# Four-layer attention and feed-forward kernel: reordered norms, scores and output halves in layer 0's attention

### What is the reference?

```python
x = x + _L0_xattn_ref(_layernorm(x), ctx_1024, ctx_1024, mask, Wq, Wk, Wv, Wo, bo)
x = x + _L0_ffn_ref(_layernorm(x), Wr, br, W1, b1, W2, b2, gamma, beta)

def _L0_xattn_ref(q, k, v, mask, Wq, Wk, Wv, Wo, bo):      # 16 heads of 64
    qh, kh, vh = heads_split(q @ Wq), heads_split(k @ Wk), heads_split(v @ Wv)
    dots = jnp.einsum('bhid,bhjd->bhij', qh, kh) * 64 ** -0.5
    dots = jnp.where(mask[:, None, :, :], mask_value, dots)
    attn = jax.nn.softmax(dots, axis=-1)
    out = jnp.einsum('bhij,bhjd->bhid', attn, vh)
    return out.transpose(0, 2, 1, 3).reshape(b, n, h * d) @ Wo + bo
```

### Which lines change?

In layer 0's attention only the first two chunks' rows are normed, and only the first chunk's turned, ahead of the loop. The turns of chunks 1 to 3 are done in the first rounds of pairs 0, 2 and 4, in bank `Y0`, and the splits of context chunks 1 to 3 in rounds 1 to 3. The first scores, their maxima, shifts and exponentials are issued ahead of the loop, after four of the first pair's twelve projections. In the loop, the norm of a finished pair is turned in the second round instead of at the end of the first; ScalarE does the copies of the output's high half ahead of the next pair's projection copies, and the exponentials between the first and second of those copies; VectorE makes the output's low half ahead of the sums. In layer 0's feed-forward stage, gamma and beta are loaded from ScalarE's queue, and GpSimd adds beta to `x` first, then splits the first weights, then clears the accumulator.

```diff
             router_sync(sp, r, w["f0_wr"], w["f0_br"])
-            sp.dma_start(gamma[:, :], w["f0_gamma"].partition_broadcast(128)).then_inc(s["affine"], 16)
-            sp.dma_start(beta[:, :], w["f0_beta"].partition_broadcast(128)).then_inc(s["affine"], 16)
             load_expert_weights(sp, m.sem, m.raw, w["f0_w"], E)
...
         def _(pool):
-            pool.memset(m.acc[:, :], 0.0).then_inc(m.sem["zeroed"], 1)
-            split_weights_lo(pool, m.sem, m.w_hi, m.w_lo, m.raw, 0, 0)
             pool.wait_ge(s["affine"], 32)
...
             pool.tensor_tensor(x, x, beta[:, :].unsqueeze(1).to_broadcast([128, B, D]), ALU.add).then_inc(s["x_beta"], 1)
+            split_weights_lo(pool, m.sem, m.w_hi, m.w_lo, m.raw, 0, 0)
+            pool.memset(m.acc[:, :], 0.0).then_inc(m.sem["zeroed"], 1)
             dense_gpsimd(pool, m, E)
...
         def _(act):
+            act.dma_start(beta[:, :], w["f0_beta"].partition_broadcast(128)).then_inc(s["affine"], 16)
+            act.dma_start(gamma[:, :], w["f0_gamma"].partition_broadcast(128)).then_inc(s["affine"], 16)
             router_scalar(act, r, "pair_bias")
...
+        TURN_AT, USED_FROM = (0, 2, 4), (1, 3, 5)
+
         def chunk(a, c):
...
             weights_lo(2)
-            norm_power_gpsimd(pool, g, n, 2)
-            norm_power_gpsimd(pool, g, n, 3)
             weights_lo(3)
-            for c in range(1, NCH):
-                context_lo(c)
             pool.wait_ge(s["consts"], 64)
...
                     normalize(R)
+                if 1 <= R < NCH:
+                    context_lo(R)
+                if R % PAIR_RUNS == 0 and R // PAIR_RUNS + 1 in TURN_AT[1:]:
+                    norm_power_gpsimd(pool, g, n, TURN_AT.index(R // PAIR_RUNS + 1) + 1)
                 pair, r = divmod(R - PAIR_RUNS, PAIR_RUNS)
...
-                    pe.wait_ge(s["proj_out"], pair * GROUPS + 8)
+                    pe.wait_ge(s["proj_out"], pair * GROUPS + (8 if pair else 4))
+                if R == 2:
+                    pe.wait_ge(s["proj_out"], 8)
                 hide = mask[:, (2 * pair + q) * S:(2 * pair + q + 1) * S].unsqueeze(1).to_broadcast([128, UG, S])
...
                 project(0, m)
-            norm_turn_tensor(pe, g, n, g.rows, bank(g, 1), 1)
+            pe.wait_ge(s["ident_b"], 1)
+            pe.wait_ge(s["masked"], 1)
+            scores(0)
             for m in range(4, 8):
                 project(0, m)
-            norm_turn_tensor(pe, g, n, g.rows, bank(g, 2), 2)
             pe.wait_ge(s["w_lo_vo"], 1)
...
                 project(0, m)
-            norm_turn_tensor(pe, g, n, g.rows, bank(g, 3), 3)
-            pe.wait_ge(s["ident_b"], 1)
-            pe.wait_ge(s["masked"], 1)
             pe.wait_ge(s["w_lo_vo"], 2)
-            pe.wait_ge(s["c_lo"], NCH)
-            pe.wait_ge(n.sem["lo"], NCH)
             for R in range(RUNS + 5):
...
                 done = pair - 1
-                if R < RUNS:
+                if 0 < R < RUNS:
                     scores(R)
+                if r == 0 and pair in TURN_AT:
+                    c = TURN_AT.index(pair) + 1
+                    if pair:
+                        pe.wait_ge(s["added"], pair - 1)
+                    norm_turn_tensor(pe, g, n, g.rows, bank(g, Y0), c)
+                if r == 0 and pair in USED_FROM:
+                    pe.wait_ge(s["c_lo"], USED_FROM.index(pair) + 2)
+                    pe.wait_ge(n.sem["lo"], USED_FROM.index(pair) + 2)
                 if r == 2 and 0 <= done:
...
                     weigh(R - 2)
+                if r == 1 and 0 <= done - 1:
+                    if pair in TURN_AT:
+                        pe.wait_ge(n.sem["lo"], TURN_AT.index(pair) + 2)
+                    norm_turn_tensor(pe, g, e, g.rows, bank(g, Y0), done - 1)
                 if pair < PAIRS - 1:
...
                     turn_y(done)
-                if r == 0 and 0 <= done - 1:
-                    norm_turn_tensor(pe, g, e, g.rows, bank(g, Y0), done - 1)
                 if R == RUNS + 1:
...
             read_out(0, 1)
-            read_out(0, 2)
-            context_hi(1)
-            norm_rows_scalar(act, n, g.x, g.rows, 2)
-            read_out(0, 3)
-            norm_hi_scalar(act, g, n, bank(g, 1), 1)
-            read_out(0, 4)
-            context_hi(2)
-            read_out(0, 5)
-            norm_rows_scalar(act, n, g.x, g.rows, 3)
-            read_out(0, 6)
-            context_hi(3)
-            read_out(0, 7)
-            norm_hi_scalar(act, g, n, bank(g, 2), 2)
-            for m in range(8, GROUPS):
+            for m in range(2, 6):
                 read_out(0, m)
-            norm_hi_scalar(act, g, n, bank(g, 3), 3)
+            exponentials(0)
+            for m in range(6, GROUPS):
+                read_out(0, m)
             act.wait_ge(s["bo"], 16)
...
                 done = pair - 1
-                if pair < PAIRS - 1:
-                    for m in groups_in(r)[:2]:
-                        read_out(pair + 1, m)
-                if R < RUNS:
-                    exponentials(R)
                 if r == 2 and 0 <= done:
...
                     out_hi(R - 2)
+                if r == 0 and pair in TURN_AT:
+                    norm_hi_scalar(act, g, n, bank(g, Y0), TURN_AT.index(pair) + 1)
+                if r == 1 and 0 <= done - 1:
+                    norm_hi_scalar(act, g, e, bank(g, Y0), done - 1)
+                if 1 <= R < NCH:
+                    context_hi(R)
+                if pair < PAIRS - 1:
+                    read_out(pair + 1, groups_in(r)[0])
+                if 0 < R < RUNS:
+                    exponentials(R)
+                if pair < PAIRS - 1:
+                    read_out(pair + 1, groups_in(r)[1])
                 if 0 <= R - 1 < RUNS:
...
                     read_out(pair + 1, groups_in(r)[2])
+                if r == 3 and pair + 1 in TURN_AT:
+                    norm_rows_scalar(act, n, g.x, g.rows, TURN_AT.index(pair + 1) + 1)
                 if r == 0 and 0 <= done - 1:
                     norm_rows_scalar(act, e, g.x, g.rows, done - 1)
-                    norm_hi_scalar(act, g, e, bank(g, Y0), done - 1)
                 if R == RUNS + 1:
...
             norm_rows_vector(dve, n, g.x, g.rows, 1)
-            stats(2)
             dve.wait_ge(s["mask"], 16)
             dve.tensor_scalar(mask[:, :], mask_words[:, :].bitcast(U8), MASKED, None, ALU.mult).then_inc(s["masked"], 1)
-            norm_rows_vector(dve, n, g.x, g.rows, 2)
-            stats(3)
-            norm_lo_vector(dve, g, n, bank(g, 1), 1)
-            norm_rows_vector(dve, n, g.x, g.rows, 3)
-            norm_lo_vector(dve, g, n, bank(g, 2), 2)
-            norm_lo_vector(dve, g, n, bank(g, 3), 3)
+            largest(0)
+            shift(0)
             for R in range(RUNS + 5):
...
                 done = pair - 1
-                if R < RUNS:
+                if 0 < R < RUNS:
                     largest(R)
...
                     norm_rows_vector(dve, e, g.x, g.rows, done - 1)
+                if 0 <= R - 2 < RUNS:
+                    out_lo(R - 2)
+                if r == 0 and pair in TURN_AT:
+                    norm_lo_vector(dve, g, n, bank(g, Y0), TURN_AT.index(pair) + 1)
+                if r == 1 and 0 <= done - 1:
+                    norm_lo_vector(dve, g, e, bank(g, Y0), done - 1)
                 if R < RUNS:
...
                     invert(R)
-                if 0 <= R - 2 < RUNS:
-                    out_lo(R - 2)
-                if r == 0 and 0 <= done - 1:
-                    norm_lo_vector(dve, g, e, bank(g, Y0), done - 1)
+                if r == 0 and pair + 1 in TURN_AT:
+                    stats(TURN_AT.index(pair + 1) + 1)
+                if r == 2 and pair + 1 in TURN_AT:
+                    norm_rows_vector(dve, n, g.x, g.rows, TURN_AT.index(pair + 1) + 1)
                 if r == 3 and 0 <= done:
```

### What did one profiled run look like?

One profiled execution on the slowest core, in us unless ns is written; L12 is line 12 of the kernel. 1 busy time (PEld: TensorE's weight loads), 2 busy tenths in 40 slices (PEclk: granted clock), 3 DMA queues, 4 the chain that ended last, 5 costly groups with the idle time before them and its releaser, 6 DMA issues. The chain is left out here.

```text
span 1411.9 us, 22000 instructions
## 1 busy us (share of the span) xinstructions
PE 1187.0 (84%) x7643; PEld 845.9 (60%) x7681; DVE 908.1 (64%) x1764; ACT 684.4 (48%) x1235; POOL 419.0 (30%) x447
## 2 busy tenths in 40 slices
PE   4888888758999973999967977996699999979967
PEld 3677777646777752444445544564476677636655
DVE  5665555637888888322257884565588888845656
ACT  4555555425777841322225643453255555445525
POOL 4222222213333331000013552563123223135621
PEclk9999999967999995999958997897699999969968
DMA  4000000000000000000000000001000000000001
GB/s 143 1 1 1 1 1 1 1 25 28 28 29 16 0 1 10 0 1 1 1 17 12 17 17 3 1 3 36 13 17 32 16 16 1 0 12 2 2 16 30
DMA packets 16600, 19.58 MB, mean 14 GB/s; under 512 B 6784, under 2 KB 12800, under 8 KB 16512
## 3 DMA queue, kind: packets, MB, share of 16 engines
q1 hardware_dynamic: 15936, 16.32, 4.0%
q10 hardware_dynamic: 576, 2.10, 0.4%
HBM read 17.36 MB, written 1.05 MB: 13 GB/s over the span
## 5 line engine op out<-in xcount | busy, mean ns | idle before, releaser
L988 DVE TENSOR_TENSOR f_h_lo<-f_h,f_h_hi 128x512 fp32r<-128x512 f32 x128 | 124.5, 973 | 22.0 <-ACT f_h_hi L921 18.8
L623 DVE TENSOR_TENSOR f_h_lo<-f_h,f_h_hi 128x512 fp32r<-128x512 f32 x144 | 118.6, 863 | 26.2 <-ACT f_h_hi L602 25.9
L1802 DVE TENSOR_REDUCE a_top<-psum 128x8 f32<-128x1024 f32 x64 | 78.4, 1224 | 85.7 <-PE psum L1565 85.7
L913 ACT ACTIVATE f_silu<-psum 128x512 f32<-128x512 f32 x128 | 76.0, 594 | 88.3 <-PE psum L69 88.3
L593 ACT ACTIVATE f_h<-psum,f_bias 128x512 f32<-128x512 f32 x144 | 97.7, 687 | 40.2 <-PE psum L69 39.8
L1968 POOL TENSOR_TENSOR a_probs<-a_probs,a_rden 128x1024 f32<-128x1024 f32 x32 | 60.7, 1896 | 189.0 <-DVE a_rden L2245 189.0
L67 PE MATMUL psum<-f_h_hi,f_w_hi 128*128 128x512 f32 (+1 forms) x272 | 109.5, 402 | 5.6 <-DVE f_h_lo L988 5.0
L981 DVE TENSOR_TENSOR f_h<-f_silu,psum 128x512 f32<-128x512 f32 x128 | 87.4, 683 | 35.6 <-ACT f_silu L913 34.1
L68 PE MATMUL psum<-f_h_lo,f_w_hi 128*128 128x512 f32 (+1 forms) x272 | 106.6, 392 | 0.0
L69 PE MATMUL psum<-f_h_hi,f_w_lo 128*128 128x512 f32 (+1 forms) x272 | 106.2, 390 | 0.0
L1695 ACT ACTIVATE a_probs_t<-psum 128x1024 f32<-128x1024 f32 x64 | 65.5, 1023 | 78.7 <-PE psum L1581 78.7
(11 more groups left out here) (308 smaller groups left out, 3129.6 us busy)
## 6 DMA issues: line engine op xcount, KB each, us to landing
f_raw<-in_f_w SPq DMA_DIRECT2D x9, 514.5 KB, 3.6
f_raw<-in_f_w SPq DMA_DIRECT2D x8, 544.0 KB, 3.4
a_qk<-in_a_w ACTq DMA_DIRECT2D x4, 512.0 KB, 7.6
f_raw<-in_f_w SPq DMA_DIRECT2D x8, 192.0 KB, 2.3
x_rows<-in_x SPq DMA_DIRECT2D x4, 256.0 KB, 9.9
ctxt<-in_ctx_t SPq DMA_DIRECT2D x4, 256.0 KB, 9.4
out_x<-x_rows SPq DMA_DIRECT2D x1, 1024.0 KB, 5.1
a_probs_t<-in_pick_expert SPq DMA_DIRECT2D x1, 512.0 KB, 3.6
```

Source lines behind the costliest of these rows:

```text
L623: dve.tensor_tensor(m.h_lo[q][:, h], m.h[q][:, h], m.h_hi[q][:, h].bitcast(F32), ALU.subtract).then_inc(s[f"h_lo{q}"], 1)
L988: dve.tensor_tensor(m.h_lo[q][0:size, h], m.h[q][0:size, h], m.h_hi[q][0:size, h].bitcast(F32), ALU.subtract).then_inc(s[f"h_lo{q}"], 1)
```

### How fast was the old version?

| what | value |
|---|---|
| median of 3 runs | 1401.12 us (1399.97 to 1408.11) |
| the profiled execution's own time | 1413.72 us |
| its span in the profile | 1411.9 us |
| mean granted TensorE clock in it | 0.897 |

### What was expected?

The prediction took layer 0's attention to be bound by TensorE and its two longest waits in the pair loop. Its terms, 25 + 3.4 + 2.5 = 31 us, took 1401 to 1370 us, range 1349 to 1391.

### Did it help?

Run time went down by 2.9%.

| what | before | after |
|---|---|---|
| median (4 runs each) | 1400.87 us (1399.97 to 1408.11) | 1361.81 us (1360.66 to 1363.58) |
| profiled execution, its own time | 1413.72 us | 1363.58 us |
| its span | 1411.9 us | 1361.8 us |
| mean granted TensorE clock in it | 0.897 | 0.909 |

The ratio of the times is 0.9711, with a 95% interval of 0.9677 to 0.9745: 39.1 us less. Executions of the kernel before scatter from 1400 to 1414 us, the longer ones at a lower listed clock (0.906 down to 0.897), and the profiled one is the longest, so the two traces differ by 50.1 us where the medians differ by 39.1.

A forecast was written before the change was run, and what follows sets the result against it.

The forecast's parts named there:

- its two waits: TensorE's waits in the pair loop: for the normed rows, 19.6 us in 7, and VectorE's low output half, 12.3 in 16.
- The loop's gain of 25 us, clock included: Layer 0's attention loop: removing both waits gains 25 us, after allowing for output projection, norm pieces and context splits there.
- the lower rate of matmuls (about 30 us): Second reading: 224 matmuls at clock 0.89 against 263 earlier at 1.00; 200 us of loop would shrink about 30 us.
- Its yardstick: The loop's early rate, 263 matmuls between 60 and 90 us at granted clock 1.00, before the pair norms begin.
- The shorter start, 3.4 us: Ahead of the loop, waits of 1.70 and 1.66 us behind copies and norms should go, 3.4 us.
- Beta's add, 2.5 us: Feed-forward: a router comparison's 3.3 us excess is the cost of GpSimd's add beside it; moved earlier, 2.5 us goes.
- The way to the other side: Turns and output halves ahead of ScalarE's projection copies stall TensorE, 42 us, ending near 1412 us; chance of slower 0.04.

### Why was the prediction right, and where its terms were off?

The prediction was 1370 us, 1349 to 1391; the kernel took 1361.8 us, and the mechanism was the predicted one. That the sum came within 8 us is in part luck: its largest term was 12 to 18 us too small, and the two small ones together too large. The main cause is the new order of the loop in layer 0's attention. With the later turn of the pair norm and the earlier output halves alone, and nothing else of the change, the kernel took 1365.2 us on a chip where the kernel before took 1408.7 and the whole change 1363.2: 43.4 of 45.4 us.

**TensorE bounds the loop, and its two waits lie on its path: right.** TensorE's listed waits from the end of the start to the end of the attention add up to about 44 us before and 17 us after. Neither order suffices. With the later turn alone the kernel took 1389.6 us against 1402.9, and the waits for the output's low half rose from 12.3 to 19.4 us. With the earlier halves alone it took 1390.0 us, and the wait for the normed rows stayed at 21.9 us.

**The loop's gain of 25 us, clock included: too small.** This is the term that was mis-sized: it measured 43.4 us on that chip, or about 37 us if the 2.0 us of the rest are taken off the 39.1 us of the main result. The prediction took the waits (31.9 us) and the lower rate of matmuls (about 30 us) for two readings of the same time. They are partly two costs. In the trace of before, a wait in the first round of a pair is followed by work at half the clock:

```profile
125.89 1.09 PE L2041 MATMUL psum<-a_probs_t,a_v 128*64 128x128 f32 x16 [0.47 <-DVE a_o_lo L2250]
...
129.92 0.28 PE L69 MATMUL psum<-x_hi,a_w_lo 128*128 128x256 f32 x1
...
132.98 0.69 PE L213 MATMUL psum<-ident,norm_rows 128*128 128x128 f32 x2 [2.78 <-ACT norm_rows L204]
133.46 1.06 PE L2011 MATMUL psum<-a_mask,ident_b 128*128 128x512 bf16 x2
134.45 2.08 PE L2016 MATMUL psum<-a_qk 64*128 64x128 f32 x16
136.47 1.97 PE L2041 MATMUL psum<-a_probs_t,a_v 128*64 128x128 f32 x16
```

The stretch of 2 us from 134 us (length, busy us of PE, PEld, DVE, ACT and POOL with their instructions, granted clock, DMA share, GB/s):

```profile
134.00:136.00 2.00, 2.00 (x16) 1.55 (x16) 0.42 (x1) 0.09 (x1) 0.13 (x1) 0.50 0.03 8
```

The 16 weighing matmuls take 1.97 us there and 1.09 us in the round before. When 24 extra matmuls filled that wait, the wait as long as ever, the granted clock stayed at 1.00 and the kernel took 1397.6 us against 1402.9. So the clock was worth 5.3 us by the medians, and 14.3 us between the two profiled spans (1411.9 and 1397.6), where the time from pair to pair fell from 34.2 to 31.4 us; the profiled execution of before, 1413.7 us, is the longest of all, and no other one was traced. The clock is thus a part of the gain and not most of it. In the traces the 26 us less waiting and these 14 us make about 41 of the 46.8 us by which the attention ends earlier. The Trainium skill, "TensorE: Matmul & The Clock Gate", section "HAM oscillation — how this bites in real kernels", describes a loop whose wait in every tile lets the clock fall again each time. The trace agrees, with a wait for ScalarE's rows in place of the wait for a transfer there: six stretches at 0.50 come once a pair, and in the loop's full pairs they vanish with the wait or with work in it.

Two more things made the term small. Its yardstick, the stretch from 60 to 90 us with 263 matmuls, had waits of its own (2.6 us); with both orders a stretch holds 291. And its 31.9 us of waits left out those of the output projection behind the same low half, which the new order removes too:

```profile
PE psum L67 <- DVE a_o_lo L2250: 6.2, 8, 1.4
```

**The shorter start, 3.4 us: it came, and was handed back.** TensorE reaches the second pair's projections at 37.1 us instead of 40.7. Not all of these 3.6 us are the change's: with the two orders alone, whose start is that of the kernel before, it was 38.7 us, and with the whole change on the same chip 35.8, 2.9 us earlier. But the chunks' norms now run inside the loop: successive pairs then take 27.5, 28.2, 27.5 and 26.8 us, against 26.8 us each with the two orders alone, 2.8 us more in all. At the end of the attention the whole change is only 0.4 us ahead of the two orders (263.0 and 263.4 us).

**Beta's add, 2.5 us: the cost moved as predicted, the gain is not shown.** The router comparison, which the prediction took to be held up by GpSimd's add of beta, fell from 3.55 to 0.29 us. The add now holds up a copy of five columns (3.28 us instead of 0.17), after which TensorE waits only 0.5 us for the first weights. In return the router starts 2.6 us later after the attention's end, because its bias is first used 5.2 us after its issue instead of 2.6 us; beta and gamma are now loaded from ScalarE's queue at the same time. From the attention's end the first gates come 0.7 us earlier. With the start's 0.4 us taken from the 2.0 us that the whole change has over the two orders alone, about 1.6 us are left for this stage, within the scatter of the executions (1364.7 to 1367.6 and 1361.2 to 1365.3 us).

**The way to the other side, late copies on ScalarE that stall TensorE 1.5 us in 28 rounds: it did not happen.** In the trace after, TensorE's listed waits in the loop hold none for the projections' copies. What came new behind ScalarE is 3.8 us in 7 waits for the copies of the turned probabilities.

### What carries over to other kernels?

When an engine that bounds a loop waits for two others, reorder for both waits at once and judge them together: with one gone the other stays or grows. Here each alone took 1.1% off and both 3.1%; whether they give more than their sum is open. A repeated wait of TensorE can cost its own length and also the half clock in the work after it, so look at the granted clock behind the wait, and add the two where it falls. Work moved out of a start into a full loop pays its time there; look at the stage's end, not at its start, for what is left.

### What did the runs show of the hardware that was not expected?

- A wait of 2.8 us with nothing on TensorE was followed by 6 to 7 us of work at a granted clock of 0.50 in four pairs one after the other, and by about 3 us in the pair before them; with 24 matmuls in the wait the clock stayed at 1.00 in all five.
- A 4 KB load from the sync queue was in use 5.2 us after its issue, against 2.6 us before, once two 64 KB broadcast loads were issued from ScalarE's queue at the same time. It was 5.0 to 5.2 us in the three traces with these loads there and 2.6 us in the five without. The Trainium skill, "DMA: Bandwidth & Descriptors", section "Issuing engines are not separate DMA queues", says that loads of all issuing engines interleave on the same DMA engines; the trace agrees, though no run took the two loads away alone.
- Beside a GpSimd add of 4.53 us, a VectorE copy of 5 columns took 3.28 us; the same copy took 0.17 us in the kernel before, where nothing ran on GpSimd. The copy ended with the add, at 274.9 us, and so did the router comparison of 3.55 us in the kernel before, at 326.35 us beside the add's 326.20.
